# Value tiles of the last attention dealt anew over four earlier stages, and solved systems returned on two queues

## The edit

Each solve stage makes 30 tiles in place of 36, the routed network 10 ahead of its expert tiles and 6 behind them, the feature products 12 as before, the feature mix 44 in place of 36. The context is laid out a second time by the host as contiguous pieces of 256 columns, and the stored values are laid out tile by tile. In the solve stage the wait for the value weights stands behind the first decay matmuls, and the second half of the solutions is returned from ScalarE's queue, each half behind its own store.

```diff
-GDN_BATCHES = 3
+SOLVE_TILES, ROUTED_TILES, PRODUCT_TILES = 30, (10, 6), 12
...
     def load(self, act, y):
-        src = self.t["c_ctxT"][self.batch + y // (NKT // 2)]
-        lo = y % (NKT // 2) * 2 * KT
-        act.dma_start(self.raw[:, y % self.SLOTS], src[:, :, lo:lo + 256]).then_inc(self.s.v_raw[y % self.SLOTS], 16)
+        act.dma_start(self.raw[:, y % self.SLOTS], self.t["c_pieces"][self.first_piece + y]).then_inc(self.s.v_raw[y % self.SLOTS], 16)
...
-        act.dma_start(self.k.values_hbm[self.batch + x // NKT][:, x % NKT, :], self.stage[:, x % 2, :])\
+        act.dma_start(self.k.values_hbm[self.first + x], self.stage[:, x % 2, :])\
...
-    TILES = GDN_BATCHES * NKT
-    FILLS = range(PAIRS, 5 * PAIRS // 2), range(5 * PAIRS // 2, TILES)
+    TILES = SOLVE_TILES
+    FILLS = range(PAIRS, 2 * PAIRS), range(2 * PAIRS, TILES)
...
+    def return_systems(eng, half):
+        eng.wait_ge(s.t_out[half], 16 * (grp + 1))
+        eng.wait_ge(s.zeroed, grp + 1)
+        for b in range(2):
+            r0 = half * SEQ + b * BLK
+            eng.dma_start(k.tt[r0:r0 + BLK, :, r0:r0 + BLK],
+                          k.scratch_t[half, b].rearrange("m r c -> r m c")).then_inc(s.t_in, 16)
...
-                         flat(tsys[half * SYS:(half + 1) * SYS])).then_inc(s.t_out, 16)
-        sp.wait_ge(s.t_out, 32 * (grp + 1))
-        sp.wait_ge(s.zeroed, grp + 1)
-        for half in range(2):
-            for b in range(2):
-                r0 = half * SEQ + b * BLK
-                sp.dma_start(k.tt[r0:r0 + BLK, :, r0:r0 + BLK],
-                             k.scratch_t[half, b].rearrange("m r c -> r m c")).then_inc(s.t_in, 16)
+                         flat(tsys[half * SYS:(half + 1) * SYS])).then_inc(s.t_out[half], 16)
+        return_systems(sp, 0)
...
     def _(pe):
-        pe.wait_ge(s.v_w, 16 * grp + 16)
         for p in range(PAIRS):
...
+            if p == 0:
+                pe.wait_ge(s.v_w, 16 * grp + 16)
             made.product(pe, p, grp * (TILES // 2 // made.SLOTS))
...
+        return_systems(act, 1)
...
@@ routed_experts @@
+        FIRST, EARLY, TILES = GROUPS * SOLVE_TILES, ROUTED_TILES[0], sum(ROUTED_TILES)
+        made = ContextValues(nc, k, t, s, ctx, "et", up[:, 0:2], (FIRST, FIRST // 2), 0)
...
         def _(sp):
+            made.load_weights(sp)
             sp.wait_ge(s.scattered, 32 * PAIRS)
...
             last.then_inc(s.counted, 1)
+
+            pe.wait_ge(s.v_w, 16)
+            for x in range(EARLY):
+                made.product(pe, x, 0)
...
+                    if i == 0:
+                        pe.wait_ge(s.v_staged, EARLY)
...
                     last.then_inc(s.downed, 1)
+            for x in range(EARLY, TILES):
+                made.product(pe, x, 0)
...
         def _(act):
+            for y in range(made.SLOTS):
+                made.load(act, y)
+            for x in range(EARLY):
+                made.evict(act, x, TILES)
...
+            for x in range(EARLY, TILES):
+                made.evict(act, x, TILES)
+            made.finish(act, TILES)
...
@@ feature_mix @@
-        FIRST = GROUPS * GDN_BATCHES + 1
-        TILES = (BATCH - FIRST) * NKT
+        FIRST = GROUPS * SOLVE_TILES + sum(ROUTED_TILES) + PRODUCT_TILES
+        TILES = BATCH * NKT - FIRST
...
@@ grouped_softmax @@
+            by_batch = k.values_hbm.rearrange("(b x) k n -> b x k n", x=NKT)
...
-                sp.dma_start(val[:, group % 2], k.values_hbm[batch][:, :, group * XD:(group + 1) * XD])\
+                sp.dma_start(val[:, group % 2], by_batch[batch][:, :, group * XD:(group + 1) * XD]
+                             .rearrange("x k n -> k x n"))\
...
@@ decoder @@
-        k.values_hbm = nc.dram_tensor("values_hbm", [BATCH, 128, NKT, XKV * XD], F32, kind="Internal").ap()
+        k.values_hbm = nc.dram_tensor("values_hbm", [BATCH * NKT, 128, XKV * XD], F32, kind="Internal").ap()
...
@@ lay_out @@
+    o["c_pieces"] = f(np.stack([ctxT[:, :, :, y * 2 * KT:y * 2 * KT + 256] for y in range(NKT // 2)], axis=1)
+                      .reshape(BATCH * NKT // 2, 128, CC, 256))
```

More of the change, by code:

```diff
@@ L450, with __init__ @@
     SLOTS = 3
-    def __init__(self, nc, k, t, s, ctx, tag, ps, batch, tiles_before):
+    def __init__(self, nc, k, t, s, ctx, tag, ps, first, tiles_before):
         self.nc, self.k, self.t, self.s, self.ps = nc, k, t, s, ps
-        self.batch, self.before = batch, tiles_before
+        self.first, self.first_piece, self.before = *first, tiles_before
         self.w = sb(nc, ctx, f"{tag}_wv", [128, CC, XKV * XD])
@@ L508, in gdn_systems_and_solve @@
     ps_v = pb(nc, ctx, "gv_psv", 2)
-    made = ContextValues(nc, k, t, s, ctx, "gv", ps_v, grp * GDN_BATCHES, grp * (GDN_BATCHES * NKT))
+    made = ContextValues(nc, k, t, s, ctx, "gv", ps_v, (grp * SOLVE_TILES, grp * (SOLVE_TILES // 2)), grp * SOLVE_TILES)
     block = ctx.enter_context(nc.Block())
@@ L855, in gated_delta_rule @@
         s = sems(nc, ctx, "gdn", "evac projected squared v_done ssq gm_done kq_done conv_done nsq_ready "
-                 "conv_step padded roots rnk2 lead a_out a_in solved t_out t_in t_zero zeroed prod "
+                 "conv_step padded roots rnk2 lead a_out a_in solved t_in t_zero zeroed prod "
                  "wz_in wo_in v_w v_ps v_staged silu z y_ready d_ready y r r_ready w w_ready o og osq ogn ogT turned out added "
-                 "wo_scaled ssq_o mean eps root fac rq", pairs="w_in v_turned emm u_ready dec_ready apt v_out", slots="v_raw")
+                 "wo_scaled ssq_o mean eps root fac rq", pairs="w_in v_turned emm u_ready dec_ready apt v_out t_out", slots="v_raw")
         gdn_gates(nc, k, t, s)
@@ L1510, in routed_swiglu @@
                  "hidden downed evicted added w_in0 w_in1 w_in2 w_in3 x_in0 x_in1 x_in2 x_in3 got0 got1 got2 got3 "
-                 "res_out0 res_out1 res_out2")
+                 "res_out0 res_out1 res_out2 v_w v_ps v_staged", pairs="v_out", slots="v_raw")
         ids = plan[0:PT, t["s_plan"].shape[1] - 2 * PAIRS:].rearrange("q (m p) -> q m p", m=2)
@@ L1529, in feature_products @@
     NH = PAIRS * QKH
+    FIRST = GROUPS * SOLVE_TILES + sum(ROUTED_TILES)
     MAGIC = 1.5 * 2.0 ** 23
@@ L1555, in feature_products @@
         ps = pb(nc, ctx, "fp_ps", 8)
-        made = ContextValues(nc, k, t, k.fv, ctx, "fp", ps[:, 2:4], GROUPS * GDN_BATCHES, 0)
+        made = ContextValues(nc, k, t, k.fv, ctx, "fp", ps[:, 2:4], (FIRST, FIRST // 2), 0)
         s = sems(nc, ctx, "fp", "loaded product biased chain ssqm norm rnorm turned copied feat argued ready sined")
@@ L1577, in _ @@
             pe.wait_ge(k.fv.v_w, 16)
-            for x in range(NKT):
+            for x in range(PRODUCT_TILES):
                 made.product(pe, x, 0)
@@ L1604, in _ @@
                 made.load(act, y)
-            for x in range(NKT):
-                made.evict(act, x, NKT)
+            for x in range(PRODUCT_TILES):
+                made.evict(act, x, PRODUCT_TILES)
             act.wait_ge(s.ssqm, 1)
@@ L1615, in _ @@
             nc.scalar.activation(k.feat[:], near[:], ACT.Sin).then_inc(s.sined, 1)
-            made.finish(act, NKT)
+            made.finish(act, PRODUCT_TILES)
         @block.vector
@@ L1679, in feature_mix @@
         ps_v = pb(nc, ctx, "fm_psv", 2)
-        FIRST = GROUPS * GDN_BATCHES + 1
-        TILES = (BATCH - FIRST) * NKT
-        made = ContextValues(nc, k, t, k.fv, ctx, "fm", ps_v, FIRST, NKT)
+        FIRST = GROUPS * SOLVE_TILES + sum(ROUTED_TILES) + PRODUCT_TILES
+        TILES = BATCH * NKT - FIRST
+        made = ContextValues(nc, k, t, k.fv, ctx, "fm", ps_v, (FIRST, FIRST // 2), PRODUCT_TILES)
         s = sems(nc, ctx, "fm", "prod scored prod2 mixed out back turned copied")
@@ L1725, in _ @@
             for x in range(TILES):
-                made.product(pe, x, NKT // 2 // made.SLOTS)
+                made.product(pe, x, PRODUCT_TILES // 2 // made.SLOTS)
             pe.wait_ge(s.back, 16)
```

## What the kernel has to compute

```python
x = x + gated_delta(_layernorm(x), ...)                       # a recurrence over time, 32 heads
x = x + attention(_layernorm(x), ctx_2048, ctx_2048, ...)     # context of 1500 rows each
x = x + routed_swiglu(_layernorm(x), ...)                     # 8 experts, 2 for each row
x = x + feature_attention(_layernorm(x), ...)
x = x + grouped_attention(_layernorm(x), ctx_2048, ...)       # below
x = x + routed_lora(_layernorm(x), ...)

# grouped_attention; its v doesn't depend on x
q = (hidden_states @ Wq).reshape(B, S, N_HEADS, HEAD_DIM)
k = (encoder_hidden_states @ Wk).reshape(B, S_enc, N_KV_HEADS, HEAD_DIM)
v = (encoder_hidden_states @ Wv).reshape(B, S_enc, N_KV_HEADS, HEAD_DIM)
```

## The kernel as it stood

| | before |
|---|---|
| median of the runs | 3434.71 us |
| profiled execution, its own time | 3430.02 us |
| its span in the trace | 3428.2 us |
| TensorE busy | 2972.7 us, 87% |
| VectorE busy | 1995.2 us, 58% |
| ScalarE busy | 1217.8 us, 36% |
| GpSimd busy | 1229.3 us, 36% |
| moved by DMA | 309.92 MB in 268802 packets |

### Profiler output for the unedited kernel

How to read it: one execution, slowest core, us unless ns; L and a number is a source line. 1 busy time by engine, 2 the same in 40 slices (tenths; PEclk the granted TensorE clock), 3 DMA queues, 4 the chain that set the end, 5 groups by cost and what they waited for, 6 DMA issues and landing times. The chain is left out here.

```text
span 3428.2 us, 45264 instructions
## 1 busy us (share of the span) xinstructions
PE 2972.7 (87%) x14908; PEld 2205.8 (64%) x14908; DVE 1995.2 (58%) x2952; ACT 1217.8 (36%) x2028; POOL 1229.3 (36%) x962
## 2 busy tenths in 40 slices
PE   6889889998998987865767768999999999999778
PEld 4439545863675475445733336888888888888665
DVE  6856776587557843231258445666767666676451
ACT  3233323233332321110112234555555555555330
POOL 2304330432143132003206246555655555564110
PEclk9999999989999998977978789999999999999979
DMA  1250034004301423747626221221212221221100
GB/s 40 60 164 19 20 96 145 8 13 139 102 15 34 142 71 158 313 158 259 236 76 185 84 105 63 70 74 63 80 60 75 69 75 60 79 66 55 38 38 11
DMA packets 268802, 309.92 MB, mean 90 GB/s; under 512 B 84544, under 2 KB 215568, under 8 KB 262816
## 3 DMA queue, kind: packets, MB, share of 16 engines
q1 hardware_dynamic: 210064, 194.52, 17.9%
q10 hardware_dynamic: 53760, 75.52, 6.7%
q0 software_dynamic: 4800, 37.63, 3.1%
HBM read 237.10 MB, written 73.29 MB: 91 GB/s over the span
## 5 line engine op out<-in xcount | busy, mean ns | idle before, releaser
L2223 POOL TENSOR_TENSOR gx_krms_sb<-gx_kmean_sb,minus_half_sb 125x4 f32<-125x4 f32 x192 | 193.9, 1010 | 422.2 <-DVE gx_kmean_sb L2270 422.1
L2091 PE MATMUL gx_ps_k<-ga_wk_sb,ga_piece_sb 128*125 128x512 f32 x1152 | 319.8, 416 | 7.6 <-PEq L1780 6.6
L2144 PE MATMUL gx_ps_o<-gx_pT_sb,gx_val_sb 125*128 125x224 f32 x1536 | 315.6, 355 | 0.0
L2114 PE MATMUL gx_ps_s<-gx_khalf_sb,gx_qhalf_sb 128*112 128x500 f32 x1152 | 293.6, 399 | 21.3 <-POOL gx_khalf_sb L2243 12.7
L2284 DVE TENSOR_REDUCE gx_negmax_sb<-gx_ps_s 112x1 f32<-112x1500 f32 x128 | 220.2, 1720 | 137.7 <-PE gx_ps_s L2114 137.5
L2144 PEld LDWEIGHTS gx_ps_o<-gx_pT_sb,gx_val_sb 125*128 125x128 f32 x1536 | 281.9, 191 | 0.3
L477 PE MATMUL gv_psv<-gv_wv_sb,gv_vraw_sb 128*128 128x512 f32 x576 | 263.3, 603 | 13.0 <-ACT gv_vstage_sb L485 12.8
L2243 POOL TENSOR_TENSOR gx_khalf_sb<-gx_kT_sb,gx_khalf_sb 128x1500 fp32r<-128x1500 f32 x64 | 217.0, 3391 | 75.1 <-ACT gx_khalf_sb L2210 75.1
L2114 PEld LDWEIGHTS gx_ps_s<-gx_khalf_sb,gx_qhalf_sb 128*112 128x112 f32 x1152 | 195.1, 176 | 74.0 <-ACT gx_prob_sb L2186 13.0
L2268 DVE TENSOR_REDUCE gx_kssq_sb<-gx_ksq_sb 125x4 f32<-125x512 f32 x192 | 131.6, 685 | 183.5 <-ACT gx_ksq_sb L2179 182.1
L2091 PEld LDWEIGHTS gx_ps_k<-ga_wk_sb,ga_piece_sb 128*125 128x125 f32 x1152 | 207.8, 190 | 47.1 <-issue 6.9
(11 more groups left out here) (322 smaller groups left out, 5940.8 us busy)
## 6 DMA issues: line engine op xcount, KB each, us to landing
gx_val_sb<-values_hbm SPq DMA_DIRECT2D x64, 768.0 KB, 5.0
values_hbm<-gv_vstage_sb ACTq DMA_DIRECT2D x144, 256.0 KB, 2.4
ca_kv_sb<-c_ctx SPq DMA_DIRECT2D x16, 1536.0 KB, 10.6
ca_kvT_sb<-c_ctxT SPq DMA_DIRECT2D x16, 1500.0 KB, 14.3
ga_raw_sb<-x_ctxT SPq DMA_DIRECT2D x48, 500.0 KB, 5.6
gv_vraw_sb<-c_ctxT ACTq DMA_DIRECT2D x72, 256.0 KB, 3.2
values_hbm<-fm_vstage_sb ACTq DMA_DIRECT2D x36, 256.0 KB, 2.5
scratch_q<-gq_qT_sb SPq DMA_DIRECT2D x8, 896.0 KB, 3.6
```

Of the source, the lines that this page charges most:

```text
L2091: last = nc.tensor.matmul(ps_k[0:KT, tile % 2, :], piece[:, slot, a, c, lo:lo + KT], wk[:, b, c, :], start=((c, a, b) == terms[0]), stop=( ...
L2114: last = nc.tensor.matmul(ps_s[0:PT, b, 0:KS], qhalf[:, j, of_q, 2 * h:2 * h + 2, :], khalf[:, h // 2 % 2, of_k, b * KS:(b + 1) * KS], sta ...
L2144: last = nc.tensor.matmul(ps_o[:, 0, 0:2 * PT], val[0:KT, h // 2 % 2, x, :], pT[:, x], start=(x == 0), stop=(x == NKT - 1))
L2223: nc.gpsimd.tensor_tensor(krms[:, tile % 2], kmean[:, tile % 2], k.minus_half[0:KT, 0:4], ALU.pow)\
```

## Expected

Each stage was costed by what ends last in it, not by TensorE. Solve stages -20 us, routed network +2, feature attention +7 gave -11 us, with 4 us more from contiguous pieces: 3420 us, range 3402 to 3436.

## On the chip

The kernel needs nearly the same time, 0.33% less.

The change made the kernel faster: 3422.83 us as the median of 7 runs (3419.82 to 3425.68) against 3435.09 us for the kernel before (median of 7, 3430.12 to 3440.51), a ratio of 0.9967 with a 95% interval of 0.9958 to 0.9976. Its profiled execution took 3420.16 us, with a span of 3418.3 us.

The account below looks back on a forecast made before the run.

Parts of the forecast that it names:

- The return ends last in a solve stage and loses its competition: Solve stage end: returns issued side by side, no longer sharing DMA engines with six value stores; 4 us saved each group.
- half of the issue time, 3.3 us: Return of the solutions: issuing side by side on two queues saves at most half of 6.6 us.
- A lower clock in the next stage: Stage after the return: TensorE is idle longer before it, so 1 us a group is deducted for a lower clock.
- The first decay matmuls no longer wait for the value weights: Solve stage start: 5.0 us wait goes, but second pair still queues behind first value tile; about 2 us won.
- The routed network: Ten and six tiles fit TensorE's idle 39.0 and 27.5 us around expert tiles; 2 us allowed for competing stores and loads.
- Eight more tiles beside the feature mix: Feature attention: 14 us of tiles against 8.5 us TensorE waited, and ScalarE must see the last store land; about 7 us cost.
- Contiguous pieces: Every stage: fewer and larger packets should help a little, say 4 us.
- the slower case: Small packets bound return, queues win under 1 us a group; feature attention loses 9, expert weights 5; about 3446 us; slower 0.11.

## Review

### Why the prediction was right, and which of its steps were off

The forecast was 3420 us and faster; 3422.83 us was measured, against 3435.09 us before. Its sum has the right total for partly wrong reasons, and in part by luck.

The main cause of the gain is that the return of the solved systems no longer shares the DMA engines with value tiles. From the store of the solutions to the next stage, a solve stage took 22.1 us before and 14.8 us after, four times. Put back alone, the single queue with the wait for both stores made it 16.3 us; with six more tiles on top of that it was 21.4 us. So of the 7.3 us, 5.1 us come from the six tiles and 1.5 us from the two queues; the remaining 0.7 us are within what the unchanged solve stage of before differed between two traces (22.1 and 21.4 us). The other part of the gain is the start of the stage, where VectorE no longer stands behind the load of the value weights: 2.2 us in a group on average.

Of the 20 us that the six tiles won over four groups, less is left in the whole. The same tiles cost 7.6 us in the routed network and 6.7 us in feature attention, and grouped attention took 9.6 us longer behind a program that they had made longer. Hence the measured 12 us are no more than what the two queues (6 us) and the start of the stage (9 us) won: with the single queue alone put back the kernel took 3431.41 us, 0.9994 of before with an interval of 0.9984 to 1.0003.

Point by point:

- *The return ends last in a solve stage and loses its competition: 4 us a group.* Right in kind and mis-sized: it was 7.3 us. The step that failed is the one that took half of the issue time, 3.3 us, as the bound for the queues and left under 1 us for the traffic; the queues won 1.5 us and the traffic 5.1 us. With the single queue put back, the issue of the four returns took 4.6 us where it had taken 6.6 us before, and the next stage stood 9.3 us behind it in place of 14.7 us. DMA work that runs beside a DMA-bound stretch should have been priced by its share of that stretch: with 36 tiles and one queue, the value tiles took 36.4% of the DMA engines' time in the 14.4 us of the return, 5.2 us.
- *A lower clock in the next stage: 1 us a group.* It did not show. TensorE idles for 12.5 us before that stage in place of 4.9 us, yet from its first DMA to the next projection's first load it took 95.1 us on average over three groups, against 95.3 us before. The clock had been low there before the change already: in the first 6 us of the next stage TensorE was granted 0.50 to 0.60 of its full clock before, and 0.50 to 0.71 after.
- *The first decay matmuls no longer wait for the value weights: 2 us a group.* Right in kind, 2.2 us on average, but the size is partly luck: it was 1.3 and 1.4 us in two groups, where TensorE was granted 0.76 of its clock in the first 14 us as before, and 3.1 us in the two where it was granted 0.88.
- *The routed network: 2 us lost.* Wrong in size: 7.6 us. The step took idle TensorE time for nearly free room. But the wait there is for DMA: the scatter of rows and the expert weights. Ten tiles bring their loads and stores into just that wait; a scatter landed 9.0 us after its issue in place of 5.4 us, and the first expert tile came 5.8 us later. With all tiles moved behind the experts it came within 0.7 us of its old place, and a scatter landed after 5.8 us. Another 2.2 us went to the tail.
- *Eight more tiles beside the feature mix: 7 us lost.* Right: its end took 6.7 us longer, and with 20 tiles in place of 44 it took about what it had taken with 36 (24.2 us against 23.4).
- *Contiguous pieces: 4 us won.* Not shown: with the tile count and the single queue of before in the solve stage, but contiguous pieces, the return took 21.4 us in place of 22.1; the kernel before with nothing but a longer TensorE program took 21.4 us as well.
- *Not foreseen: grouped attention, 9.6 us lost.* TensorE's program ahead of the loop over pairs of sequences became 149 instructions longer: the solve stage is the body of a loop that runs four times, so six tiles fewer in it and 24 more elsewhere make 18 tiles more in the program, each with four matmuls and four weight loads, 144 instructions. In five of the loop's six turns TensorE then waits about 2.4 us for no other engine, and nine packets of instructions of 16 KB (18 packets, 0.29 MB in two turns) are moved in a turn where there had been one in two turns; a turn took 149.8 us in place of 147.1 us. With 107 further instructions ahead, 256 in all, the wait and the packets vanish and a turn takes 147.1 us again; with 149 added to the kernel before, they appear there, and that kernel takes 1.0032 of its time. So it is the place of the loop in the program, and not the new layout of the values. No gain of the padded kernel as a whole is clear of the noise, though: it took 3421.06 us. The prediction had no term for the length of a program.

The Trainium skill, "Runtime: NRT & Kernel Launch", section "Instruction fetch mechanics", says that the sequencer fetches instructions in blocks of 16 KB (256 instructions), that TensorE's instruction memory holds 128 KB, and that a taken branch to a target outside of the current window of two such blocks costs a fetch before execution goes on. The traces agree on the size of a packet (0.29 MB in 18), and on a wait once in a turn, in the turns behind the first; a shift of 256 instructions, the one shift that was run, undid the effect. They don't agree with a window of two blocks: where a turn is fetched again it takes nine packets, and yet in the kernel before one packet was fetched in two turns. Which blocks are held at the branch no run here shows.

The errors of the sum thus nearly cancelled, which is luck: the return gave 29.2 us where 16 had been counted (12 with the clock), and the routed network and grouped attention took 15 us more than the 2 us that had been allowed. The forecast for the slower case, 3446 us, left out the 8 us that the sum had counted for the start of the solve stages; with them its terms come to at most 3441 us.

### What to carry to other kernels

Idle time of an engine is free room for work only if what it waits for is not what the new work uses. A value tile, with a store of 256 KB and half of a load of 256 KB, needs 1.8 us of TensorE; ahead of the expert tiles, where TensorE was idle and the wait was for DMA, each still cost about 0.5 us, and beside the return of the solutions about 0.85 us. Price what is moved into a stretch by the resource that bounds the stretch, not by the engine that is free in it. And when code is added ahead of a long loop, look at the instruction queues over one turn before and after: here a loop came to be fetched again in every turn after its first, and 107 instructions of padding ended that.

### What the runs showed of the hardware

A loop can stall by its place in the program: with 149 more TensorE instructions ahead of it TensorE waited about 2.4 us in each turn after the first, and with 256 more not at all.

The projection of the gated delta rule has more than one speed, in the same code and the same trace. The windows from its last weight load to the end, two groups of the kernel before (span, busy time of each engine, granted clock, DMA share, GB/s):

```profile
398.05:453.49 55.44, 49.16 (x229) 34.93 (x228) 44.49 (x54) 15.87 (x30) 18.84 (x10) 0.91 0.03 10
718.52:778.07 59.55, 53.83 (x229) 38.94 (x228) 44.10 (x54) 15.87 (x30) 17.64 (x10) 0.83 0.03 9
```

and of the kernel after with 107 further instructions ahead of its pair loop:

```profile
388.08:449.94 61.86, 55.78 (x233) 40.53 (x231) 44.38 (x54) 16.04 (x30) 16.44 (x10) 0.81 0.03 9
```

The same work takes 55.4 us at a mean granted clock of 0.91 and up to 61.9 us at 0.81. It happened in one group of four before, in two after and in three of the kernel after with 107 more instructions ahead of its pair loop, and a difference of 6 us in one group is as large as the spread between runs of the kernel after. What decides it in a group stays open; the code of this stage is the same in all of these kernels.
